# Projection of a fused decoder layer: transposes of two tiles in a row, more buffers of rotated heads, copies of values two tiles later

## The chip, the cores and the metric

The kernel runs on one core of one Trainium2 chip. The metric is the time of one execution in microseconds (us) on the device. Three executions of the kernel before gave 2437.64, 2438.04 and 2438.17 us; their median, 2438.04 us, is the time before.

## The reference

The input `x` has 64 sequences of 32 tokens with 512 features, 2048 tokens in all. Four layers add to it in turn. The first is attention with a paged cache:

```python
q = x @ Wq.T   # 32 heads of 128
k = x @ Wk.T   # 8 heads of 128
v = x @ Wv.T
q = rope(rmsnorm(q, q_norm_w), pos)
k = rope(rmsnorm(k, k_norm_w), pos)
# 512 cached keys by the block table, masked by cache_seqlens, and the 32 own
probs = softmax(q @ k_all.T * SCALE)
x = x + (probs @ v_all) @ Wo.T
```

Here `rmsnorm(t, w)` is `t * rsqrt(mean(t*t) + 1e-6) * w` over the 128 elements of a head, and `rope` turns the two halves of a head against each other: `[t1*cos - t2*sin, t2*cos + t1*sin]`. Three adapter layers of width 512 (one gated over eight experts, two with low-rank weights named by each sequence) follow. The change touches only the computation of q, k and v.

## The kernel before

The program has three stages, one after the other: `project` (the products with Wq, Wk and Wv, norm and rotation), `attend`, and `finish` (Wo and the three adapter layers). `project` writes q, k and v to DRAM (`q_spill`, `k_spill`, `v_spill`), and `attend` reads them back for one sequence at a time.

**Tiles of the projection.** The 6144 output columns are 12 slices of 512 (four heads), the tokens are 16 tiles of 128. That makes 192 products, counted by `n`. The order of the slices is: one slice of v (n = 0 to 15), eight of q and two of k (n = 16 to 175, 160 tiles in all), and the second slice of v (n = 176 to 191). Inputs and weights are each split in two fp32r halves, so a product is twelve matmuls of 512 columns into one PSUM bank (L728 to L730, three for each of the four 128-row chunks). Four banks `acc` rotate.

**What follows a product.** Each engine runs its own hand-written order, a loop over `n` that is fully unrolled. A q or k tile passes through these steps:

- ScalarE squares the bank (`square`, L568), VectorE sums the squares for each head (`total`, L685), ScalarE takes the root (L557), VectorE the reciprocal (`invert`, L673), and ScalarE scales the four heads out of the bank into `normed` (`drain`, L562, four activations). That frees the bank.
- VectorE multiplies with the straight table (`go_straight`, L666), GpSimd with the crossed one (`cross`, L498), and VectorE adds both into `roped` (`add`, L680). `roped` has two buffers.
- TensorE transposes the four heads of `roped` into one of two PSUM banks `flip` (`turn`, L738). ScalarE copies that bank to `stage` (`stage_turned`, L545). After four tiles SyncE stores the group of 1 MB (`store`, L424).

A tile of v has one copy from its bank to `stage` (`stage_values`, L552) and the store (L418).

**The order on each engine.** TensorE: the product of tile n, then the transposes of tile n - 3. ScalarE, in step n: the copy of turned tile n - 4, the root and the drain of tile n - 1, the square of tile n; in a slice of v the copy of tile n in place of the square. VectorE, in step n: straight product of n - 2, reciprocal of n - 1, sum of both products of n - 2, sum of squares of n. GpSimd: `cross` of n - 2, and at four tiles of every slice the split of a part of the next slice's weights (L458, L460).

**The waits that matter.** The product of n waits until the bank of n - 4 is drained (or, for v, copied). The transposes of a tile wait for its `roped` (`roped_done`), and for the copy of the tile two before it out of the same `flip` bank (`staged_qk`):

```python
def turn(n):
    m, i = qk_before(n), n % 2
    pe.wait_ge(roped_done, m + 1)
    at_least(pe, staged_qk, m - 1)
```

The first copy of a group of four waits until the group two before it, in the same half of `stage`, has been stored (`wait_stage`). SyncE issues in program order: the stores, and between the stores of the last slice the first loads for attention (`first_batch`, which waits for all stores of the eleven slices before, L370). GpSimd's first gathers of cached values (L138) wait for the same. The first scores of attention (L1008) wait until all but two of the copies of values are out, since they use those banks:

```python
if n == 0:
    pe.wait_ge(copied, NV * NT - 2)
```

Of the kernel before, what the change touches and what calls it, by code (L numbers as in the profile page):

```python
# [15 lines left out]
P = 128  # L16
# [4 lines left out]
NT = TOK // P  # L21
HQ, HK, HD = 32, 8, 128
# [10 lines left out]
HS = SLICE // HD  # L33
# [24 lines left out]
def at_least(engine, sem, value):  # L58

    if not (isinstance(value, int) and value <= 0):  # L60
        engine.wait_ge(sem, value)
# [166 lines left out]
def project(nc, block, sem, ident, seq_f, pages, page_row, in_page_i, key_index, q_t, k_t, v_c, v_named, wo_early, wo_start, stored, loads,  # L228
            x_t, w_qkv, q_norm_w, k_norm_w, inv_freq, block_table, seqlens, q_dram, k_dram, v_dram):


    MM_BANKS = 4
    ORDER = [NQ + NK, *range(NQ + NK), *range(NQ + NK + 1, NSL)]
    KIND = ["q" if i < NQ else "k" if i < NQ + NK else "v" for i in ORDER]
    TILES = NSL * NT
# [4 lines left out]
    with ExitStack() as ctx:  # L240
        def sb(name, shape, dt=F32):
            return ctx.enter_context(nc.sbuf_tensor(name, shape, dt))

        def part(buffer, start, shape, dt=F32):

            names = " ".join(f"d{i}" for i in range(len(shape) - 1))
            sizes = {f"d{i}": n for i, n in enumerate(shape[1:])}
            n = int(np.prod(shape[1:]))
            ap = buffer[:, start:start + n]
            ap = ap if dt == F32 else ap.bitcast(dt)  # L250
            return ap.rearrange(f"p ({names}) -> p {names}", **sizes)
# [21 lines left out]
        straight, crossed = {"q": tabs[0], "k": tabs[1]}, {"q": tabs[2], "k": tabs[3]}  # L273

        part_c = part(q_t[:, 0].rearrange("p g n -> p (g n)"), 0, [P, 2, HS, HD])
        roped = part(q_t[:, 1].rearrange("p g n -> p (g n)"), 0, [P, 2, HS, HD])

        x_hi = nc.alloc_sbuf_tensor_at("x_hi", [P, DC, TOK], F32R, offset=wo_start)
        stage = part(wo_flat, DC * TOK, [P, 2, QUARTER * SLICE])
# [4 lines left out]
        minus_norm = sb("minus_norm", [P, 2, HALF])  # L284
        squares = sb("squares", [P, 2, HS, HD])
        normed = sb("normed", [P, 2, HS, HD])

        angle, turns = (buf[:, :, :, :].rearrange("p i h d -> p (i h d)").rearrange("p (t n) -> p t n", n=HALF)
                        for buf in (squares, normed))
# [47 lines left out]
        flipped = sem("flipped")  # L337
# [3 lines left out]
        def kind(n):  # L341

            return KIND[n // NT] if 0 <= n < TILES else None

        def is_qk(n):

            return kind(n) in ("q", "k")
# [171 lines left out]
        @block.scalar  # L519
        def _(act):  # L520
            def upper(k):
                cols, q, raw = piece(k)
                if k < 2:
                    act.wait_ge(x_first, 16)
                else:
                    act.wait_ge(x_in[q % 2], 16 * (q // 2 + 1))
                nc.scalar.activation(x_hi[:, :, cols], x_raw[:, q % 2, :, raw], ACT.Copy).then_inc(x_hi_done, 1)

            def sine(i):
                act.wait_ge(angles_done, i + 1)  # L530
                nc.scalar.activation((sin, cos)[i], (reduced, angle)[i], ACT.Sin).then_inc(trig_done, 1)

            def wait_stage(n):
                if n % QUARTER == 0:
                    g = group_of(n)
                    at_least(act, stored[g % 2], 16 * (g // 2))

            def stage_of(n):
                t = n % QUARTER
                return stage[:, group_of(n) % 2, t * SLICE:(t + 1) * SLICE]  # L540

            def stage_turned(n):
                act.wait_ge(flipped, qk_before(n) + 1)
                wait_stage(n)
                nc.scalar.activation(stage_of(n).rearrange("p (b h s) -> p b h s", h=HS, s=S),  # L545
                                     flip[n % 2][:, :].rearrange("p (h b s) -> p b h s", h=HS, s=S), ACT.Copy)\
                    .then_inc(staged_qk, 1)

            def stage_values(n):
                act.wait_ge(mm_done, n + 1)  # L550
                wait_stage(n)
                nc.scalar.activation(stage_of(n), acc_of(n)[:, :], ACT.Copy).then_inc(staged_v, 1)  # L552

            def drain(n):
                m, i = qk_before(n), n % 2
                act.wait_ge(summed, m + 1)
                nc.scalar.activation(rms[:, i], sumsq[:, i], ACT.Sqrt, bias=eps[:, 0:1], scale=1.0 / HD)\  # L557
                    .then_inc(rooted, 1)
                act.wait_ge(rstd_done, m + 1)
                at_least(act, roped_done, m - 1)  # L560
                for h in range(HS):
                    last = nc.scalar.activation(normed[:, i, h], acc_of(n)[:, h * HD:(h + 1) * HD], ACT.Copy,  # L562
                                                scale=rstd[:, i, h:h + 1])
                last.then_inc(drained, 1)

            def square(n):
                act.wait_ge(mm_done, n + 1)
                nc.scalar.activation(squares[:, n % 2], acc_of(n)[:, :].rearrange("p (h d) -> p h d", d=HD),  # L568
                                     ACT.Square).then_inc(squared, 1)

            upper(0)
            for c in range(DC):
                act.wait_ge(w_first[c], 16)
                nc.scalar.activation(w_hi[:, 0, c], w_raw[:, 0, c], ACT.Copy).then_inc(w_hi_done, 1)
            for k in range(1, 4):
                upper(k)
            for n in range(TILES + 4):
                if is_qk(n - 4):
                    stage_turned(n - 4)
                if is_qk(n - 1):  # L580
                    drain(n - 1)
                if is_qk(n):
                    square(n)
                elif kind(n) == "v":
                    stage_values(n)
                if n in LATE:
                    upper(LATE[n])
                if n in SINES_AT:
                    sine(SINES_AT.index(n))

        @block.vector
        def _(dve):
# [82 lines left out]
            def add(n):  # L675
                m, i = qk_before(n), n % 2
                dve.wait_ge(straight_done, m + 1)
                dve.wait_ge(crossed_done, m + 1)
                at_least(dve, flipped, m - 1)
                nc.vector.tensor_tensor(roped[:, i], part_s[:, :, :], part_c[:, i], ALU.add)\  # L680
                    .then_inc(roped_done, 1)

            def total(n):
# [13 lines left out]
        @block.tensor  # L697
        def _(pe):
            pe.wait_ge(ident_done, 2)

            def first_tile():

                toks, bank = slice(0, P), acc_of(0)[:, :]
                pe.wait_ge(x_hi_done, 1)
                for c in range(DC):
                    pe.wait_ge(w_hi_done, c + 1)
                    pe.matmul(bank, x_hi[:, c, toks], w_hi[:, 0, c], start=c == 0, stop=False)
                pe.wait_ge(x_split, 1)
                for c in range(DC):
                    pe.matmul(bank, x_lo[:, c, toks], w_hi[:, 0, c], start=False, stop=False)  # L710
                pe.wait_ge(first_split, DC)
                for c in range(DC):
                    last = pe.matmul(bank, x_hi[:, c, toks], w_lo[:, 0, c], start=False, stop=c == DC - 1)
                last.then_inc(mm_done, 1)

            def multiply(n):
                s, t = n // NT, n % NT
                if t == 0:
                    split_wait(pe, s)
                if s == 0 and t in dict(PIECES):  # L720
                    pe.wait_ge(x_split, [lo for lo, _ in PIECES].index(t) + 1)
                if is_qk(n - MM_BANKS):
                    pe.wait_ge(drained, qk_before(n - MM_BANKS) + 1)
                elif n >= MM_BANKS:
                    pe.wait_ge(staged_v, v_before(n - MM_BANKS) + 1)
                bank, toks = acc_of(n)[:, :], slice(t * P, (t + 1) * P)
                for c in range(DC):
                    pe.matmul(bank, x_hi[:, c, toks], w_hi[:, s % 2, c], start=c == 0, stop=False)  # L728
                    pe.matmul(bank, x_hi[:, c, toks], w_lo[:, s % 2, c], start=False, stop=False)  # L729
                    last = pe.matmul(bank, x_lo[:, c, toks], w_hi[:, s % 2, c], start=False, stop=c == DC - 1)  # L730
                last.then_inc(mm_done, 1)

            def turn(n):
                m, i = qk_before(n), n % 2
                pe.wait_ge(roped_done, m + 1)
                at_least(pe, staged_qk, m - 1)
                for h in range(HS):
                    last = pe.transpose(flip[i][:, h * P:(h + 1) * P], roped[:, i, h], ident[:, :])  # L738
                last.then_inc(flipped, 1)

            first_tile()
            for n in range(1, TILES):
                multiply(n)
                if is_qk(n - 3):
                    turn(n - 3)

        return mm_done, staged_v

# [883 lines left out]
```

## Time and profile before

| | |
|---|---|
| median of three executions | 2438.04 us |
| the profiled execution, its own time | 2440.32 us |
| its span, first to last instruction | 2438.5 us |
| TensorE matmuls busy | 2395.5 us (98%) |
| VectorE busy | 1418.3 us (58%) |
| ScalarE busy | 1365.0 us (56%) |
| GpSimd busy | 769.9 us (32%) |
| mean granted TensorE clock | 0.996 |

Busy time is the time in which at least one instruction of an engine was running; matmuls overlap in the pipeline, and their ends are modelled. "Span" is one execution from its first to its last instruction. The projection fills about the first quarter of the span, attention the half behind it, and the adapter layers the last quarter. "Idle before, releaser" in a row says how long the engine had nothing to run before this instruction and whose work ended that.

### The profile page before, as it was taken

Reading aid. Unit: us, or ns where it says so; the run is one execution under the profiler, and the core shown is the slowest. Engines: PE = TensorE matmul, PEld = TensorE weight load, DVE = VectorE, ACT = ScalarE, POOL = GpSimd, SP = SyncE. Lnnn points to the kernel's source line nnn. Section 1 sums busy time; section 2 is a strip of 40 time slices with the busy share of each in tenths; the row PEclk is TensorE's granted clock in tenths of the full one; section 3 lists DMA queues with packets and bytes.
Section 4 is the critical chain, followed back from the end, with each engine's and each line's share of the span. In section 5 each row is a group of like instructions: output and inputs, shape, how many; then the busy total and the mean of one; then the engine's idle time right before and its main releaser. Section 6 shows DMA issues by size and latency. Waiting matters only on the chain.

```text
span 2438.5 us, 48070 instructions
## 1 busy us (share of the span) xinstructions
PE 2395.5 (98%) x14960; PEld 2060.7 (85%) x14960; DVE 1418.3 (58%) x3834; ACT 1365.0 (56%) x3340; POOL 769.9 (32%) x852
## 2 busy tenths in 40 slices
PE   8999999999999999999999999999999999999998
PEld 7877777777888989989999999999998788888886
DVE  5777777775366666666666666666665443443333
ACT  4777777776466666666666666666666222222221
POOL 5666666665122233332222222222222101111111
PEclk9999999999999999999999999999999999999999
DMA  5233332323998988998989999998886233333331
GB/s 207 71 115 100 92 104 87 104 87 116 327 343 286 286 282 286 287 288 283 293 282 299 292 291 288 286 296 289 293 289 231 83 99 102 100 106 93 101 104 46
DMA packets 390749, 488.55 MB, mean 200 GB/s; under 512 B 53536, under 2 KB 325152, under 8 KB 387616
## 3 DMA queue, kind: packets, MB, share of 16 engines
q1 hardware_dynamic: 353696, 351.89, 46.0%
q0 software_dynamic: 36864, 134.23, 16.5%
q8 instruction: 108, 1.77, 0.3%
q14 instruction: 81, 0.66, 0.1%
HBM read 397.89 MB, written 88.08 MB: 199 GB/s over the span
## 4 chain that ended last, share of the span: by engine, by line
PE 69%; POOL 10%; issue 8%; ACT 4%; DVE 4%; SPq 3%; DMA 2%; POOLq 0%; DVEq 0%; ACTq 0%
PE s_bank L1008 18%; PE o_bank L1020 16%; PE pt L1055 8%; POOL q_t L498 7%; PE proj L1502 4%; PE proj L1504 4%; PE proj L1503 4%; ACT normed L562 3%; POOL w_hi L458 2%; PE o_bank L1036 2%; POOL w_lo L460 1%; PE acc L728 1%; DVE probs L977 1%; PE acc L729 1%; PE acc L730 1%
## 5 line engine op out<-in xcount | busy, mean ns | idle before, releaser
L977 DVE CUSTOM_DVE_ANT_0 probs<-s_bank,mask 128x544 f32<-128x544 f32 x512 | 371.0, 725 | 428.6 <-PE s_bank L1008 427.9
L932 ACT ACTIVATE probs<-probs,neg_max 128x544 f32<-128x544 f32 x512 | 383.9, 750 | 407.9 <-DVE neg_max L977 407.9
L1008 PE MATMUL s_bank<-k_t,q_t 128*128 128x288 f32 (+1 forms) x2048 | 557.3, 395 | 6.7 <-DVE neg_max L977 2.5
L1020 PEld LDWEIGHTS o_bank<-p_t,v_c 128*128 128x128 f32 x4096 | 527.5, 192 | 29.2
L1020 PE MATMUL o_bank<-p_t,v_c 128*128 128x128 f32 x4096 | 540.0, 275 | 0.0
L1008 PEld LDWEIGHTS s_bank<-k_t,q_t 128*128 128x128 f32 x2048 | 349.1, 190 | 67.8 <-DVE neg_max L977 11.1
L138 POOL DMA_INDIRECT v_c<-in_v_rows,v_row x256 | 255.4, 998 | 301.2 <-PE o_bank L1020 260.6
L728 PE MATMUL acc<-w_hi,x_hi 128*128 128x512 f32 x764 | 314.9, 412 | 0.0
L1055 PE MATMUL pt<-ident,probs 128*128 128x128 f32 x2048 | 310.8, 274 | 0.0
L498 POOL TENSOR_TENSOR q_t<-normed,v_c 128x256 f32<-128x256 f32 x320 | 248.8, 798 | 182.3 <-ACT normed L562 180.3
L904 ACT ACTIVATE p_t<-pt 128x512 f32<-128x512 f32 x512 | 295.8, 578 | 10.3 <-PE pt L1055 1.2
L729 PE MATMUL acc<-w_lo,x_hi 128*128 128x512 f32 x764 | 301.4, 395 | 0.0
L730 PE MATMUL acc<-w_hi,x_lo 128*128 128x512 f32 x764 | 300.2, 393 | 0.0
L958 DVE TENSOR_SCALAR probs<-probs,inv_sum 128x512 f32<-128x512 f32 x512 | 245.7, 480 | 0.0
L1055 PEld LDWEIGHTS pt<-ident,probs 128*128 128x128 f32 x2048 | 238.1, 142 | 7.8
L562 ACT ACTIVATE normed<-acc,k_t 128x128 f32<-128x128 f32 x640 | 182.5, 368 | 106.8 <-DVE k_t L673 106.8
L134 POOL TENSOR_TENSOR v_row<-page_row,in_page_i 128x4 int32<-128x4 int32 x64 | 12.6, 198 | 634.1 <-PE o_bank L1020 625.7
L685 DVE TENSOR_REDUCE k_t<-squares 128x4 f32<-128x512 f32 x160 | 109.7, 686 | 141.8 <-ACT squares L568 141.8
L1284 POOL TENSOR_TENSOR up_lo<-up,up_hi 128x512 fp32r<-128x512 f32 x32 | 41.2, 1288 | 430.4 <-ACT up_hi L1319 430.4
L730 PEld LDWEIGHTS acc<-w_hi,x_lo 128*128 128x128 f32 x764 | 143.8, 188 | 33.3
L728 PEld LDWEIGHTS acc<-w_hi,x_hi 128*128 128x128 f32 x764 | 143.8, 188 | 26.4
L729 PEld LDWEIGHTS acc<-w_lo,x_hi 128*128 128x128 f32 x764 | 144.4, 189 | 25.5
(154 smaller groups left out, 3440.2 us busy)
## 6 DMA issues: line engine op xcount, KB each, us to landing
k_t<-in_k_pages SPq DMA_DIRECT2D x1024, 128.0 KB
q_spill<-wo_early SPq DMA_DIRECT2D x32, 1024.0 KB, 5.2
q_t<-q_spill SPq DMA_DIRECT2D x64, 512.0 KB
o_spill<-o_t SPq DMA_DIRECT2D x64, 512.0 KB, 5.2
raw<-o_spill SPq DMA_DIRECT2D x64, 512.0 KB, 3.5
k_t<-in_w_qkv SPq DMA_DIRECT2D x11, 1024.0 KB, 8.1
v_spill<-wo_early SPq DMA_DIRECT2D x8, 1024.0 KB, 7.2
k_spill<-wo_early SPq DMA_DIRECT2D x8, 1024.0 KB, 5.1
```

What stands on the lines that cost most here:

```text
L138: pool.indirect_dma_start(out=v_c[:, par, c], out_offset=None, in_=v_rows[:, :], in_offset=bass.IndirectOffsetOnAxis(ap=v_row[:, par, c:c ...
L498: last = nc.gpsimd.tensor_mul(part_c[:, i, :, lo:lo + HALF], normed[:, i, :, hi:hi + HALF], cr[:, t, lo:lo + HALF].unsqueeze(1).broadcast_ ...
L562: last = nc.scalar.activation(normed[:, i, h], acc_of(n)[:, h * HD:(h + 1) * HD], ACT.Copy, scale=rstd[:, i, h:h + 1])
L728: pe.matmul(bank, x_hi[:, c, toks], w_hi[:, s % 2, c], start=c == 0, stop=False)
L729: pe.matmul(bank, x_hi[:, c, toks], w_lo[:, s % 2, c], start=False, stop=False)
L730: last = pe.matmul(bank, x_lo[:, c, toks], w_hi[:, s % 2, c], start=False, stop=c == DC - 1)
L904: nc.scalar.activation(p_t[:, i].rearrange("p c n -> p (c n)"), pt[i][:, :], ACT.Copy).then_inc(pt_out, 1)
L932: nc.scalar.activation(probs[:, j % SLOTS_P], probs[:, j % SLOTS_P], ACT.Exp, scale=-1.0, bias=neg_max[:, j % 2:j % 2 + 1], accum_out=row_ ...
L977: nc.vector.tensor_tensor_reduce(out=probs[:, j % SLOTS_P], in0=s_run, in1=mask[:, par], scale=-SCALE, scalar=3.0e38, op0=ALU.add, op1=ALU ...
L1008: last = pe.matmul(s_bank[:, columns].rearrange("p (s t) -> p s t", t=PSIZE), q_t[:, par, g], k_t[:, par, slots, g], start=True, stop=True)
L1020: last = pe.matmul(o_of(n), v_c[:, par, c, g * HD:(g + 1) * HD], p_t[:, i, c], start=g < QUAD and c == 0, stop=False)
L1055: last = pe.transpose(pt[i][:, c * ROWS:(c + 1) * ROWS], probs[:, n % SLOTS_P, c * P:(c + 1) * P], ident[:, :])
```

## The change

- TensorE issues the transposes of two tiles one after the other, behind every second product: after the product of an even n those of n - 5 and n - 4. Before, those of n - 3 stood behind every product.
- `roped` has four buffers in place of two, in memory of its own rather than inside `q_t`; VectorE's sum waits for the transposes of the tile four before it, not two before.
- ScalarE copies turned tile n - 6 in step n, not n - 4.
- In the second slice of v, ScalarE copies tile n - 2 in step n, not n.

```diff
+    ROPED = 4
...
-        roped = part(q_t[:, 1].rearrange("p g n -> p (g n)"), 0, [P, 2, HS, HD])
...
+        roped = sb("roped", [P, ROPED, HS, HD])
...
             for n in range(TILES + 4):
-                if is_qk(n - 4):
-                    stage_turned(n - 4)
+                if is_qk(n - 6):
+                    stage_turned(n - 6)
                 if is_qk(n - 1):
                     drain(n - 1)
                 if is_qk(n):
                     square(n)
-                elif kind(n) == "v":
+                elif kind(n) == "v" and n < NT:
                     stage_values(n)
+                if kind(n - 2) == "v" and n - 2 >= NT:
+                    stage_values(n - 2)
...
-                at_least(dve, flipped, m - 1)
-                nc.vector.tensor_tensor(roped[:, i], part_s[:, :, :], part_c[:, i], ALU.add)\
+                at_least(dve, flipped, m - ROPED + 1)
+                nc.vector.tensor_tensor(roped[:, n % ROPED], part_s[:, :, :], part_c[:, i], ALU.add)\
                     .then_inc(roped_done, 1)
...
-                    last = pe.transpose(flip[i][:, h * P:(h + 1) * P], roped[:, i, h], ident[:, :])
+                    last = pe.transpose(flip[i][:, h * P:(h + 1) * P], roped[:, n % ROPED, h], ident[:, :])
...
             for n in range(1, TILES):
                 multiply(n)
-                if is_qk(n - 3):
-                    turn(n - 3)
+                if n % 2 == 0:
+                    for m in (n - 5, n - 4):
+                        if is_qk(m):
+                            turn(m)
```

TensorE, behind a product late in the q and k tiles, before (each row is an instruction or several alike, with the semaphores that it waits for; `flip0` and `flip1` are the banks of the transposes, `acc` those of the products, and the memory called `q_t` holds `roped` here):

```order
L730 MATMUL acc1<-w_hi,x_lo 128x512
L738 MATMUL flip0<-ident,q_t 128x128 [waits staged_qk,roped_done]
L738 MATMUL flip0<-ident,q_t 128x128 x3
L728 MATMUL acc2<-w_hi,x_hi_67 128x512 [waits drained]
L729 MATMUL acc2<-w_lo,x_hi_67 128x512
```

The same place in the changed program, behind an even product:

```order
L733 MATMUL acc0<-w_hi,x_lo 128x512
L741 MATMUL flip1<-ident,roped 128x128 [waits staged_qk,roped_done]
L741 MATMUL flip1<-ident,roped 128x128 x3
L741 MATMUL flip0<-ident,roped 128x128 [waits staged_qk,roped_done]
L741 MATMUL flip0<-ident,roped 128x128 x3
L731 MATMUL acc1<-w_hi,x_hi_67 128x512 [waits drained]
```

Eight transposes now stand between two products, in two groups that each wait for themselves, and the next boundary between products has none.

ScalarE, from the square of the last k tile (n = 175) on, before:

```order
L568 ACTIVATE squares<-acc3 128x512 [waits mm_done]
L545 ACTIVATE wo_early<-flip0 128x512 [waits stored1,flipped]
L557 ACTIVATE k_t<-k_t 128x4 [waits summed]
L562 ACTIVATE normed<-acc3,k_t 128x128 [waits roped_done,rstd_done]
L562 ACTIVATE normed<-acc3,k_t 128x128 x3
L552 ACTIVATE wo_early<-acc0 128x512 [waits stored0,mm_done]
L545 ACTIVATE wo_early<-flip1 128x512 [waits flipped]
L552 ACTIVATE wo_early<-acc1 128x512 [waits mm_done]
L545 ACTIVATE wo_early<-flip0 128x512 [waits flipped]
L552 ACTIVATE wo_early<-acc2 128x512 [waits mm_done]
L545 ACTIVATE wo_early<-flip1 128x512 [waits flipped]
L552 ACTIVATE wo_early<-acc3 128x512 [waits mm_done]
```

And in the changed program:

```order
L569 ACTIVATE squares<-acc3 128x512 [waits mm_done]
L546 ACTIVATE wo_early<-flip0 128x512 [waits flipped]
L558 ACTIVATE k_t<-k_t 128x4 [waits summed]
L563 ACTIVATE normed<-acc3,k_t 128x128 [waits roped_done,rstd_done]
L563 ACTIVATE normed<-acc3,k_t 128x128 x3
L546 ACTIVATE wo_early<-flip1 128x512 [waits flipped]
L546 ACTIVATE wo_early<-flip0 128x512 [waits stored1,flipped]
L553 ACTIVATE wo_early<-acc0 128x512 [waits stored0,mm_done]
L546 ACTIVATE wo_early<-flip1 128x512 [waits flipped]
L553 ACTIVATE wo_early<-acc1 128x512 [waits mm_done]
L546 ACTIVATE wo_early<-flip0 128x512 [waits flipped]
L553 ACTIVATE wo_early<-acc2 128x512 [waits mm_done]
```

Here `wo_early` is the memory of `stage`. The copy that follows the last square is that of turned tile 172 before, and of 170 in the changed program; up to the last drain the kinds of operations and their order are the same.

## Rows read from the trace of the kernel before

**Rows 1.** Windows view, steady part of the projection: busy time of each engine, clock, DMA.
```profile
72.00:610.00 538.00, 529.53 (x2573) 422.70 (x2572) 373.01 (x626) 381.64 (x1102) 348.84 (x398) 1.00 0.33 98
```

**Rows 2.** Waits, 60 to 600 us: engine, line, waited for; us, times, longest.
```profile
DVE k_t L685 <- ACT squares L568: 130.8, 159, 1.7
ACT normed L562 <- DVE k_t L673: 106.8, 160, 0.8
ACT k_t L557 <- DVE k_t L685: 43.3, 159, 0.8
```

**Rows 3.** Source L568 (squares): count, duration in ns, first and last start; its waits.
```profile
L568 ACT ACTIVATE squares<-acc x160: 597/614/620, 58.0 to 590.7; 128x512 f32<-128x512 f32 x160
...
  PE acc L730: 2.1, 1
```

**Rows 4.** Timeline of ScalarE: start us, us, engine, line, operation, idle before.
```profile
299.35 0.61 ACT L568 ACTIVATE squares<-acc 128x512 f32<-128x512 f32 x1
299.82 0.62 ACT L545 ACTIVATE wo_early<-flip 128x512 f32<-128x512 f32 x1
300.71 0.30 ACT L557 ACTIVATE k_t<-k_t 128x4 f32<-128x4 f32 x1 [0.27 <-DVE k_t L685]
301.65 1.14 ACT L562 ACTIVATE normed<-acc,k_t 128x128 f32<-128x128 f32 x4 [0.65 <-DVE k_t L673]
302.67 0.61 ACT L568 ACTIVATE squares<-acc 128x512 f32<-128x512 f32 x1
```

**Rows 5.** Timeline of VectorE, the same tile.
```profile
299.99 0.69 DVE L685 TENSOR_REDUCE k_t<-squares 128x4 f32<-128x512 f32 x1 [1.06 <-ACT squares L568]
300.60 0.94 DVE L666 TENSOR_TENSOR k_t<-normed,v_c 128x512 f32<-128x512 f32 x1
301.45 0.17 DVE L673 RECIPROCAL k_t<-k_t 128x4 f32<-128x4 f32 x1
```

**Rows 6.** Timeline of TensorE: first and last matmul of a product, turn, next product.
```profile
299.94 0.48 PE L728 MATMUL acc<-w_hi,x_hi 128*128 128x512 f32 x1
...
302.57 0.40 PE L730 MATMUL acc<-w_hi,x_lo 128*128 128x512 f32 x1
302.81 0.60 PE L738 MATMUL flip<-ident,q_t 128*128 128x128 f32 x4
303.17 0.48 PE L728 MATMUL acc<-w_hi,x_hi 128*128 128x512 f32 x1
303.48 0.39 PE L729 MATMUL acc<-w_lo,x_hi 128*128 128x512 f32 x1
```

**Rows 7.** Lines view, 0 to 620 us: busy us, mean ns, idle before, releaser.
```profile
L738 PE MATMUL flip<-ident,q_t 128*128 128x128 f32 x640 | 98.5, 276 | 8.5 <-DVE q_t L680 8.0
```

**Rows 8.** Timeline of TensorE: the first product behind the turn that follows product 176.
```profile
591.25 0.48 PE L728 MATMUL acc<-w_hi,x_hi 128*128 128x512 f32 x1
```

**Rows 9.** Timeline of ScalarE: last square, two copies of turned tiles, copies 188, 189.
```profile
590.74 0.61 ACT L568 ACTIVATE squares<-acc 128x512 f32<-128x512 f32 x1
591.22 0.62 ACT L545 ACTIVATE wo_early<-flip 128x512 f32<-128x512 f32 x1
...
598.05 0.59 ACT L545 ACTIVATE wo_early<-flip 128x512 f32<-128x512 f32 x1
...
629.65 1.09 ACT L552 ACTIVATE wo_early<-acc 128x512 f32<-128x512 f32 x2 [6.30 <-DMA v_spill<-wo_early]
```

**Rows 10.** Timeline of SyncE's queue: last k stores, first load for attention, v store.
```profile
588.54 10.50 SPq L424 DMA_DIRECT2D k_spill<-wo_early  x2
...
604.48 0.35 SPq L119 DMA_DIRECT2D k_t<-k_spill  x1
...
618.19 0.43 SPq L418 DMA_DIRECT2D v_spill<-wo_early  x1
```

**Rows 11.** Source L424, stores of q and k: issue to landing.
```profile
DMA to landing us min/median/max: 5.0/5.1/6.6
```

**Rows 12.** Timeline of TensorE: first scores of attention.
```profile
633.55 1.08 PE L1008 MATMUL s_bank<-k_t,q_t 128*128 128x288 f32 x4
```

## The prediction

> **What bounds the kernel now.** I looked first for who paces the projection. The page gives TensorE as 98% busy, and in the steady part of the projection its clock is granted in full and it is busy for 529.53 of 538 us [rows 1]. That suggests TensorE, but its busy time is modelled, so I went on to the waits.
>
> TensorE waits in its turns (the four transposes of a tile) for VectorE's sum, L680 [rows 7]. Look at the other side: does the chain that ends in this sum ever wait for TensorE? ScalarE squares each of the 160 q and k tiles; it waited for a product once, 2.1 us at the first tile [rows 3]. All its other idle time there is for VectorE: for the reciprocal 160 times, for the sum of squares 159 times, and VectorE's sum of squares in turn waits for the squares 159 times [rows 2]. The copies L545 have no wait in that list. So ScalarE and VectorE run in a ring of their own, about a tile behind TensorE.
>
> One turn of the ring: square at 299.35, sum of squares at 299.99, straight product at 300.60, reciprocal at 301.45, drain at 301.65, next square at 302.67 [rows 4, 5]. The steps are 0.64, 0.61, 0.85, 0.20 and 1.02 us, together 3.32 us. The copy of a turned tile (0.62 us from 299.82) lies between square and root, in the shadow of the sum of squares, and ends 0.27 us before the root starts [rows 4]. Over all tiles the ring takes (590.7 - 58.0) / 159 = 3.350 us a tile [rows 3].
>
> TensorE alone would be faster: from the first matmul of a product, 299.94, to that of the next, 303.17, it is 3.23 us for twelve matmuls and a turn without a wait [rows 6]. The difference, 0.12 us on 159 tiles, 19 us, is what TensorE loses. It shows as waits for L680 [rows 7] (8.0 us before matmuls, more before weight loads), but their length is set by the ring.
>
> **The change, part by part.**
>
> *Transposes in pairs.* No instruction goes; 80 of 160 changes between products and transposes go. What does one cost? The last matmul of a product starts at 302.57, the second of the next at 303.48; less two pitches of 0.23 us (a product's twelve starts, 299.94 to 302.57, with the long first one, below, taken off) the turn costs 0.45 us [rows 6]. Four transposes that take 0.60 us with 0.276 us for one start 0.11 us apart [rows 6, 7], so 0.44 us are the transposes, and a change costs 0.01 us: 0.8 us for 80. Bounds: nothing, and 0.08 us each (what the first product matmul behind a turn takes beyond 0.23 us: 303.17 to 303.48), 6 us. I take the small end, as the pitch accounts for the rest. Either way it comes off an engine that the ring paces, and is worth nothing here. The Trainium skill (TensorE: Matmul & The Clock Gate, section Back-to-back issue gap) gives about 81 ns for each matmul of 128 columns in a sustained stream with its weight loads; by that, four would take an estimated 0.32 us, the other 0.12 us would be the change, and 80 fewer would take 10 us off TensorE's work. The trace shows 0.11 us inside a group, and the measurement decides.
>
> *Later transposes.* They no longer wait for L680: the sum of the tile four behind is out long before. But look what is late next. The second turn of a pair, tile n - 4, needs its `flip` bank empty, and ScalarE copies tile n - 6 out of it at the head of step n, behind the square of n - 1. That copy starts 0.48 us and ends 1.1 us after the square [rows 4]. TensorE, which now reaches its turn 0.1 to 0.3 us after this square (302.81 against 302.67 here [rows 4, 6]), would start the second turn 0.6 to 0.75 us after it. So it waits there, for L545 in place of L680, and is pinned to the same ring. Each pair costs it 6.46 us of work against 6.70 us of the ring, so some 0.24 us of waits a pair remain, again 19 us in all.
>
> Does the new wait close a ring through TensorE that is slower? From the second turn (1.15 us after the square of n - 1), turn 0.45 us and product 2.78 us end product n + 1 at 4.4 us; its square is due at 6.7 us. Product n + 2 ends at 7.2 us, its square is due at 10.0 us. Margin over 2 us: no.
>
> *Four buffers.* VectorE's add has no wait for `flipped` now and gets none: zero. Order and kinds of ScalarE's operations up to the last drain are unchanged: ring unchanged, 3.350 us.
>
> *The end of the k tiles.* Here something moves onto the path. (a) TensorE: before, it starts product 177 at 591.25, with the turns of 174 and 175 still to come [rows 8]. After, the turn of 172 must wait for the copy of 170, the one from 591.22 to 591.84 [rows 9]; with 0.05 us to notice and 0.45 us for the turn, product 177 starts at 592.35, with three turns to come. That is 1.1 + 0.45 = 1.55 us later at the end of the last product.
>
> (b) The last k store. Before, the copy of tile 175 runs at 598.05 and ends at 598.64 [rows 9]. After, its turn stands behind product 180: 592.35 + 4 products of 2.78 us + 2 turns of 0.45 us = 604.4, the turn until 604.8, the copy until 605.4. It is 6.8 us later. On that store hang, in SyncE's queue, the first loads of attention (604.48), behind them the store of v tiles 180 to 183 (618.19), which lands at 629.6 and lets ScalarE copy tiles 188 and 189 (629.65, two in 1.09 us) [rows 9, 10]; and on copy 189 hangs the first score (630.75, with the score at 633.55 behind the last product: 2.8 us in hand [rows 12]). Shifted by 6.8 us, copy 189 is out at 637.55. The score then starts at 637.6 and not at 635.1: 4.0 us later than before.
>
> Bounds of (b): at best the chain is absorbed and only the 1.55 us of (a) stay. At worst the store lands as late as the slowest, 6.6 us after its issue [rows 11] and not 5.8 (598.64 to 604.48), and the first v store, issued 0.6 us behind it and not 2.8, leaves 0.7 us more of its transfer in front of the loads: 5.5 us. I take 4.3: the shift of rows 9 and 10 plus a little of the second. The Trainium skill (DMA: Bandwidth & Descriptors, the cost table) has about 2.0 us plus bytes over 436 GB/s for a transfer; for 1 MB an estimated 4.4 us. With it in place of 5.8 the sum would be 2.9 us; the trace never shows less than 5.0 [rows 11].
>
> *Copies of v two tiles later.* They follow the turned copies in the order, and keep TensorE's bank waits: product 180 needs copy 176, which waits for the store of the group that ends with tile 171. Its copy now follows the last drain, one ring step after the last square: 590.74 + 3.33 = 594.07, and ends at 594.7; the store lands 5.1 us later, copy 176 is out at 600.4, and TensorE is there at 601.6. Product 184 needs copy 180, behind the store of (b): 605.4 + 5.8 + 0.6 = 611.8 against 613.1. No wait, with 1.2 us in hand.
>
> **Sum.** 0 (ring) + 0 (changes) + 4.3 (end) us. Against the profiled execution (span 2438.5, its own time 2440.32 us) that is 2444.6; against the median of 2438.04 us, which the measurement will be compared with, 2442.3 us, or +0.18%. A difference under 0.2% (4.9 us) is about what a measurement of this kernel cannot tell from none.
>
> **Rivals.**
> 1. *The delay at the end is mostly absorbed* (the first loads or the store land earlier than by shift, the 2.8 us in hand grow): between 1.5 and 3 us, 2440.0. For it: SyncE's queue is partly its own issue time. Against: all first loads and gathers start from the same store.
> 2. *Slower*: a store of 1 MB takes over 6.3 us (601.6 less the 0.6 us copy, from 594.7), so product 180 waits for copy 176; that delays the turn and store of tile 175, the first loads, and product 184 likewise. With 7.2 us per store, 0.9 us at each of the two waits, and 1.4 us more for the last k store itself: 4.3 + 0.9 + 0.9 + 1.4 = 7.5, 2445.5 us. It decides from 6.3 us on; the slowest of 40 took 6.6 [rows 11].
> 3. *TensorE paces after all*, and the waits for L680 vanish: 19 us less, plus 1.5 for (a): 2420.5. Against it: one wait for a product in 160 squares.
> 4. *The change between products and transposes is what costs* (the skill's pitch), and TensorE paces: 10 us less, 2428. It needs rival 3's condition too, and a pitch that the trace does not show.
> 5. *The change leaves the trace as it was* but for small shifts of ScalarE's ring (other memory for `roped`, PSUM accesses apart): 1% of a ring step, 0.03 us on 159 tiles, is 5 us either way.
>
> **How the numbers follow.** Forecast 0.48, rival 1 0.20, rival 2 0.16, rival 3 0.05, rival 4 0.03, rival 5 0.08. Faster by over 0.2%: rivals 3, 4 and a third of 5, 0.10. Slower by over 0.2% is over 2442.9: rival 2, a third of the forecast and a third of 5, 0.35. Same: the rest, 0.55. The range leaves out rivals 3 and 4 and the far ends: 2437.5 to 2446.5 us; the forecast's own is 2441 to 2444.
>
> **What would show it.** Squares 3.35 us apart, and no wait of ScalarE for products: the ring. TensorE's turns waiting for L546 (the copy) and no longer for the sum: the new pin. Eight transposes 0.11 us apart, 0.89 us a pair. The last copy of a turned tile at 605, the first load of attention at 611, the first score near 638. A square pitch near 3.23 us, or a first score before 620, would make the prediction wrong; a first score at 635 would be rival 1, waits of a product for copies L553 rival 2.

## The result, and the profile after

| | median, us | executions | ratio to before (95%) |
|---|---|---|---|
| before | 2437.26 | 6, 2435.57 to 2438.17 | |
| changed | 2446.40 | 6, 2442.93 to 2448.56 | 1.0033 (1.0022 to 1.0044) |

The changed kernel is 9.1 us slower by the medians; the ratio says 0.33%. The forecast was 2442.3 with a range up to 2446.5: slower was right, but the forecast size was half of the measured one. The profiled execution is the fastest of the six (2442.93 us, span 2441.1); the others lie up to 5.6 us above it. The profiled execution of the kernel before took 2440.32 us, more than any of the six in the table. So the two traces lie only 2.6 us apart, and they show less than the medians' loss.

The pace of the projection did not change. The squares of the changed kernel (view of the source line; the line numbers have moved by one to five) run from 57.3 to 590.1, 3.351 us a tile, and again waited for a product once; compare [rows 3]:

```profile
L569 ACT ACTIVATE squares<-acc x160: 597/615/620, 57.3 to 590.1; 128x512 f32<-128x512 f32 x160
...
  PE acc L733: 2.1, 1
```

Its waits between 60 and 600 us (engine, line, waited for; us, times, longest), to be read beside [rows 2, 7]:

```profile
ACT normed L563 <- DVE k_t L676: 106.9, 160, 0.8
ACT k_t L558 <- DVE k_t L688: 44.4, 159, 0.8
PEld flip L741 <- issue: 24.9, 78, 1.0
...
PE flip L741 <- ACT wo_early L546: 3.4, 18, 0.8
```

ScalarE waits for VectorE as before, to 1.2 us. TensorE's waits for the sum are gone. In their place stand 78 waits of weight loads (PEld), about one for each pair, which the profile mostly puts down to nothing ("issue") and 18 times to the copy L546. The timeline of TensorE and ScalarE at one pair shows what they are:

```profile
298.62 0.62 ACT L569 ACTIVATE squares<-acc 128x512 f32<-128x512 f32 x1
...
301.95 0.61 ACT L569 ACTIVATE squares<-acc 128x512 f32<-128x512 f32 x1
302.43 0.62 ACT L546 ACTIVATE wo_early<-flip 128x512 f32<-128x512 f32 x1
```

```profile
302.31 0.39 PE L733 MATMUL acc<-w_hi,x_lo 128*128 128x512 f32 x1
302.54 1.29 PE L741 MATMUL flip<-ident,roped 128*128 128x128 f32 x8
303.58 0.48 PE L731 MATMUL acc<-w_hi,x_hi 128*128 128x512 f32 x1
```

The eight transposes take 1.04 us from first start to next product. In the run after_ring below, where nothing holds them up, the same takes 0.79 us. The 0.25 us more are a pause in the middle of the pair, before its second turn, whose bank is being copied from 302.43 to 303.05. The timeline from 303.16 on shows the second turn alone:

```profile
303.20 0.63 PE L741 MATMUL flip<-ident,roped 128*128 128x128 f32 x4
```

It starts 0.14 us after the copy's end. In 73 pairs of the steady part this distance is 0.14 or 0.15 us each time. So it is the copy that holds the pairs, also where the profile says "issue". The pause in the middle of the pair is 0.29 us in the median of the 73.

The place of the loss is the end of the k tiles. ScalarE there (compare [rows 9]):

```profile
590.14 0.61 ACT L569 ACTIVATE squares<-acc 128x512 f32<-128x512 f32 x1
...
604.44 0.60 ACT L546 ACTIVATE wo_early<-flip 128x512 f32<-128x512 f32 x1 [2.64 <-PE flip L741]
...
635.93 2.06 ACT L553 ACTIVATE wo_early<-acc 128x512 f32<-128x512 f32 x4 [11.62 <-DMA v_spill<-wo_early]
```

SyncE's queue (compare [rows 10]; the first row's two stores begin at 594.11 and 605.06):

```profile
594.11 11.32 SPq L425 DMA_DIRECT2D k_spill<-wo_early  x2
...
610.31 0.35 SPq L119 DMA_DIRECT2D k_t<-k_spill  x1
...
625.96 0.43 SPq L419 DMA_DIRECT2D v_spill<-wo_early  x1
```

TensorE at the first scores (compare [rows 12]):

```profile
637.16 1.78 PE L1013 MATMUL s_bank<-k_t,q_t 128*128 128x288 f32 x4 [2.50 <-ACT wo_early L553]
639.88 2.18 PE L1013 MATMUL s_bank<-k_t,q_t 128*128 128x288 f32 x4 [0.94 <-DVE neg_max L982]
```

The last copy of a turned tile starts 6.4 us later than before, the first load of attention 5.8 us, the copies of v tiles 188 and on 6.3 us, the first scores 3.6 us, all close to the forecast (604.8, 611, 637.6). The first scores' rows show what was not forecast: four score matmuls take 2.18 us and not 1.18. The windows view (columns: stretch, us, busy us and count of PE, PEld, DVE, ACT, POOL, granted clock, DMA share, GB/s) gives the reason, first the kernel before, then the changed one:

```profile
630.00:660.00 30.00, 27.45 (x182) 23.43 (x181) 17.21 (x60) 17.73 (x39) 0.23 (x1) 1.00 0.79 279
```

```profile
630.00:660.00 30.00, 25.35 (x124) 19.73 (x123) 12.53 (x43) 13.25 (x28) 0.00 (x0) 0.83 0.76 267
```

The granted clock is at its lower level (1.2 GHz, half of the full one) for 10.2 us of this stretch, from 637.55 on. Behind it the sixth exponential of attention starts at 653.17 in place of 645.94: the 3.6 us have become 7.2.

### The profile page after: what moved, and what is told of

Same layout as the page of the kernel before. It is cut to its first block, busy times and chain, and to the rows that moved or that the text cites. A ratio compares the mean times of both kernels' runs of the same rounds, so it can differ in the third digit from the quotient of the medians.

```text
span 2441.1 us, 48070 instructions
## 1 busy us (share of the span) xinstructions
PE 2397.4 (98%) x14960; PEld 2066.3 (85%) x14960; DVE 1419.0 (58%) x3834; ACT 1364.2 (56%) x3340; POOL 770.0 (32%) x852
## 4 chain that ended last, share of the span: by engine, by line
PE 70%; POOL 10%; issue 7%; ACT 5%; DVE 4%; SPq 2%; DMA 2%; POOLq 0%; DVEq 0%; ACTq 0%
PE s_bank L1013 19%; PE o_bank L1025 17%; PE pt L1060 9%; POOL q_t L499 7%; PE proj L1507 4%; PE proj L1509 4%; PE proj L1508 4%; ACT normed L563 3%; PE o_bank L1041 2%; POOL w_hi L459 2%; POOL w_lo L461 1%; DVE probs L982 1%; PE wide L1549 1%; PE wide L1550 1%; PE slim L1538 1%
## 5 line engine op out<-in xcount | busy, mean ns | idle before, releaser
L731 PE MATMUL acc<-w_hi,x_hi 128*128 128x512 f32 x764 | 307.5, 402 | 0.0
L1289 POOL TENSOR_TENSOR up_lo<-up,up_hi 128x512 fp32r<-128x512 f32 x32 | 41.2, 1287 | 429.0 <-ACT up_hi L1324 429.0
```

## The experiments

Since executions start their projection up to 2 us apart, the places below are measured in each profile from the last square (590.74 before), which marks the end of the ring's work. The last two columns are medians and ratios of all executions; the others are from one profile each. The runs after_wo, before_wo and both_wo stand under 7 and 8.

| kernel | squares, us a tile | last square to first scores | first scores to sixth exponential | median, us | ratio (95%) |
|---|---|---|---|---|---|
| before | 3.350 | 42.8 | 12.4 | 2437.3 | |
| changed | 3.351 | 47.0 | 16.0 | 2446.4 | 1.0033 (1.0022 to 1.0044) |
| v_copies_late | 3.354 | 42.8 | 12.4 | 2436.8 | 0.9998 (0.9989 to 1.0007) |
| late_last_turn | 3.353 | 45.1 | 12.5 | 2441.7 | 1.0020 (1.0011 to 1.0029) |
| prompt_tail | 3.351 | 44.8 | 12.4 | 2440.7 | 1.0012 (1.0003 to 1.0021) |
| single_four | 3.357 | 41.2 | 12.4 | 2438.2 | 1.0006 (0.9997 to 1.0015) |
| fill_gap | 3.354 | 47.9 | 12.5 | 2445.4 | 1.0027 (1.0018 to 1.0036) |
| before_ring | 3.221 | 45.7 | 13.6 | 2420.3 | 0.9929 (0.9916 to 0.9943) |
| after_ring | 3.194 | 49.3 | 15.5 | 2418.7 | 0.9928 (0.9914 to 0.9941) |
| both | 3.194 | 46.5 | 12.4 | 2418.4 | 0.9923 (0.9911 to 0.9935) |

**1. Who sets the pace: before_ring.**

```diff
             for n in range(NT, TILES + 2):
-                if is_qk(n - 2):
-                    go_straight(n - 2)
                 if is_qk(n - 1):
                     invert(n - 1)
                 if is_qk(n - 2):
+                    go_straight(n - 2)
                     add(n - 2)
```

> The kernel before with one edit on VectorE: in each step the reciprocal of tile n - 1 is issued ahead of the straight product of n - 2, not behind it. Ring theory (ScalarE and VectorE pace the projection, 3.35 us a tile, and the reciprocal waits 0.45 us for the straight product in it): the ring alone would take about 2.95 us, so TensorE paces with 3.23 us a tile; squares 3.23 us apart, waits of ScalarE's squares for products appear, waits of TensorE for L680 go, 19 us less: 2419 us. Rival (TensorE's work and its waits for the sum are the bound of themselves): the sum L680 is not earlier, at most 1 us of difference, 2438.

Source view of its squares:

```profile
L568 ACT ACTIVATE squares<-acc x160: 597/600/617, 56.6 to 568.7; 128x512 f32<-128x512 f32 x160
...
  PE acc L729: 22.7, 107
```

3.221 us a tile in place of 3.350, 107 waits of ScalarE for products in place of one, and 17 us less. Not an instruction was taken from TensorE. The ring between ScalarE and VectorE set the pace of the kernel before, whose TensorE was 98% busy by the page of its profile.

**2. Pairs where TensorE sets the pace: after_ring.** The same edit on the changed kernel.

> The changed kernel with the same edit on VectorE (reciprocal ahead of the straight product). Now TensorE paces, so pairs of turns are measured against single ones where it counts. Ring theory with turns of 0.44 us either way: 3.22 us a tile; the late last k store still delays the first scores by 2.2 us and lets the clock fall (3.6 us): 4 to 6 us above the kernel before with this edit, some 2424 us. Rival (a change between products and transposes costs 0.12 us, so pairs save 10 us): 4 us below the kernel before with this edit, 2415 us, and two tiles take 6.3 us rather than 6.46.

The squares run from 57.5 to 565.3:

```profile
L569 ACT ACTIVATE squares<-acc x160: 598/615/623, 57.5 to 565.3; 128x512 f32<-128x512 f32 x160
```

That is 507.8 us where before_ring takes 512.1. Ahead of the last of these products TensorE has issued 155 turns in after_ring and 156 in before_ring, one turn fewer (0.45 us). The other 3.9 us, on 78 changes between products and transposes that are gone, are 0.05 us each. The timelines say the same: two tiles from product to product in after_ring, 299.56 to 305.97 with the pair's eight transposes,

```profile
299.56 0.48 PE L730 MATMUL acc<-w_hi,x_hi 128*128 128x512 f32 x1
...
305.18 1.03 PE L740 MATMUL flip<-ident,roped 128*128 128x128 f32 x8
305.97 0.48 PE L730 MATMUL acc<-w_hi,x_hi 128*128 128x512 f32 x1
```

6.41 us, and one tile in before_ring,

```profile
300.82 0.48 PE L727 MATMUL acc<-w_hi,x_hi 128*128 128x512 f32 x1
...
303.69 0.60 PE L737 MATMUL flip<-ident,q_t 128*128 128x128 f32 x4
304.05 0.48 PE L727 MATMUL acc<-w_hi,x_hi 128*128 128x512 f32 x1
```

3.23 us, or 6.46 for two. So pairs save TensorE work, but under half of the 0.12 us each that the rival needs. In the profiles this is given back at once: the last matmul of the products starts at 611.1 in after_ring and 614.2 in before_ring, and both start their first scores near 614.5, after_ring with 3.07 us of waiting before them. The two are not apart in time (2418.7 and 2420.3 us): the first theory expected 4 to 6 us more, the rival 4 us less, and neither came true. Part of it is the clock. The first theory counted its fall against after_ring alone, but before_ring's profile has one too, 3.4 us from 618.97, though no pause of TensorE near it is over 1 us:

```profile
616.45 1.18 PE L1007 MATMUL s_bank<-k_t,q_t 128*128 128x288 f32 x4 [0.94 <-DVE neg_max L976]
618.46 1.72 PE L1007 MATMUL s_bank<-k_t,q_t 128*128 128x288 f32 x4 [0.82 <-DVE neg_max L976]
```

**3. The end of the k tiles, undone: prompt_tail.** The core of the edit to the changed kernel (TensorE; ScalarE copies tiles 171 to 175 in one step):

```diff
-                if n % 2 == 0:
-                    for m in (n - 5, n - 4):
+                end = NT + QKS
+                pairs = {end + 1: (end - 3, end - 2), end + 2: (end - 1,)}
+                for m in pairs.get(n, (n - 5, n - 4) if n % 2 == 0 else ()):
```

> The changed kernel, except behind the last k product: the turns of tiles 173 and 174 follow product 177, that of 175 follows product 178 (not 178 and 180), and ScalarE copies tiles 171 to 175 one after the other before the first copy of v. Theory (the loss is the late last k store, which delays the first scores and then lets the clock fall): last copy of a turned tile near 600 us, first scores at about 635 with no wait for the copy L553 and no slow clock behind them, time 1.5 us above before, some 2439 us; against the changed kernel 6 to 8 us less. Rival (the loss is spread over the projection, through the paired turns): no change against the changed kernel, 2446. Rival (attention starts late because of the copies of v two tiles later): those are kept, so again 2446.

ScalarE in it:

```profile
599.92 0.60 ACT L546 ACTIVATE wo_early<-flip 128x512 f32<-128x512 f32 x1 [2.57 <-PE flip L743]
...
631.48 1.09 ACT L553 ACTIVATE wo_early<-acc 128x512 f32<-128x512 f32 x2 [5.70 <-DMA v_spill<-wo_early]
```

The copy at 599.92 was forecast for 600. The copies at 631.48 are out before the last product (635.97 less 0.23), no wait stands at the first scores, the clock is granted in full up to 660 us. It takes 5.7 us less than the changed kernel (6 to 8 were expected), and the intervals do not meet. Some 3.5 us above before remain, against 1.5 expected. Its profile has a wait of 2.85 us for queries at 713.2, twice that of before, although its last k store is not late, and 3.4 us of slow clock behind it. Its first scores start 2.0 us later than before against the last square; the prediction's step (a) had 1.55.

**4. The end of the k tiles, done alone: v_copies_late and late_last_turn.** v_copies_late is the kernel before with only the change's edit to `stage_values`. late_last_turn is that with the last turn moved, and its copy on ScalarE moved to match (TensorE's part of the edit):

```diff
-                if is_qk(n - 3):
+                last_qk = NT + QKS - 1
+                if is_qk(n - 3) and n - 3 < last_qk:
                     turn(n - 3)
+                if n == last_qk + 5:
+                    turn(last_qk)
```

> The kernel before with the copies of the second slice of v two tiles later, alone. Theory: they follow the turned copies that were late anyway and the last k store keeps its time (598.7), first scores at 633.5; 2437 us, no difference. Rival (the change's loss is in these copies): slower by 4 us or more.

> The kernel before, single turns three tiles behind, two roped buffers, with the copies of v two tiles later, and the one turn of the last k tile moved from behind product 178 to behind product 180. Theory (the late last k store is what costs): last copy of a turned tile near 604, first load of attention near 609, first scores near 636 in place of 633.5, slow clock likely behind them; 2441 to 2444 us. Rival (the pairs, or the four buffers, are what costs): no change to the copies of v alone, 2437 us.

The late copies of v cost nothing: 42.8 us from the last square to the first scores, as before. One turn of 160, moved by two products, costs 5 us. TensorE in late_last_turn:

```profile
636.98 1.16 PE L1016 MATMUL s_bank<-k_t,q_t 128*128 128x288 f32 x4 [2.16 <-ACT wo_early L552]
...
695.63 1.18 PE L1016 MATMUL s_bank<-k_t,q_t 128*128 128x288 f32 x4 [2.54 <-DMA q_t<-q_spill]
```

2.16 us of waiting at the first scores, and another 2.54 us for the queries of the fourth sequence. Waits for queries that reach the matmuls add up to 4.1 us in this profile, and to 1.7 us before (the longest 1.48). No slow clock followed here, though the idle stretch was almost as long as the changed kernel's.

**5. The lag without the pairs: single_four.**

```diff
-                if n % 2 == 0:
-                    for m in (n - 5, n - 4):
-                        if is_qk(m):
-                            turn(m)
+                if is_qk(n - 4):
+                    turn(n - 4)
```

> The changed kernel with single turns: the turn of tile n - 4 behind every product (no pairs), its copy in step n of ScalarE for tile n - 5; four buffers and the copies of v two tiles later are kept. Theory: the turn waits neither for the sum nor for the copy, TensorE runs up to 2.3 us further ahead of the ring (which stays at 3.35 us a tile); the last turn follows product 179, its copy ends near 599, no wait at the first scores, which start at about 632; 1.5 to 2 us below the kernel before, 2436 us. Rival (what hurts is four buffers elsewhere in memory or the late copies of v, not the pairs): as slow as the changed kernel, 2446. Rival (pairs are worth their changes saved): slower than the changed kernel apart from the end.

From the last square to the first scores it is 1.6 us shorter than before, as the reading said. But in this profile the squares run 0.007 us a tile slower and began 0.5 us later, which takes the gain back. 2438.2 us is no difference from before, where 2436 was expected. Four buffers and the late copies of v are in it, so neither is a cause of the loss. The other half of the edit, not shown, lets ScalarE copy turned tile n - 5 in step n.

**6. The idle stretch, filled: fill_gap.**

```diff
                 par, g = j // HK, j % HK
+                if isinstance(n, int) and n == 0:
+                    for _ in range(24):
+                        pe.transpose(o_banks[3][:, 0:P], ident[:, :], ident[:, :])
```

> The changed kernel with 24 transposes of the identity, into a bank that nobody reads, between the last product and the first scores. They leave out nothing of the computation and take about 2.6 us of the 2.9 us in which TensorE had nothing to do there. Clock theory (the idle stretch at the first scores is what lets the granted clock fall to 0.5 for 10 us behind it): the first scores start where they did, near 637.2, no slow stretch between 630 and 660 us, the sixth exponential 3.6 us earlier; 2443 us. Rival (the slow clock there has another cause, such as the waits between the first scores): the slow stretch stays, 2446.5 us.

Its timeline of TensorE and a window behind the first scores:

```profile
638.15 1.15 PE L1016 MATMUL s_bank<-k_t,q_t 128*128 128x288 f32 x4 [0.76 <-ACT wo_early L553]
...
696.88 1.20 PE L1016 MATMUL s_bank<-k_t,q_t 128*128 128x288 f32 x4 [3.24 <-DMA q_t<-q_spill]
```

```profile
630.00:660.00 30.00, 26.70 (x167) 22.70 (x166) 14.27 (x50) 14.87 (x32) 0.00 (x0) 1.00 0.79 281
690.00:710.00 20.00, 16.76 (x119) 15.14 (x118) 9.27 (x32) 9.55 (x23) 2.31 (x3) 0.91 1.05 377
```

The slow clock behind the first scores is gone in this profile, and the sixth exponential comes 2.6 us earlier than in the changed kernel (650.6 against 653.2), although the first scores start 0.9 us later against the last square. But TensorE then runs into the loads: 3.24 us of waiting at 696.88, with 3.4 us of slow clock from 697.92 on. The time, 2445.4 us where 2443 was expected, is not clear of the changed kernel's. One reading is that the slow clock at the first scores partly covered a wait that comes some 60 us later; no run tests this.

**7. Less traffic behind the first scores: after_wo and before_wo.** The six 1 MB loads of Wo, in the sequences 1 to 3 of attention, are moved to the sequences 2 to 5 (counted from 0):

```diff
-        WO_WITH = [range(0, 0), range(0, 2 * HS, HS), range(2 * HS, 4 * HS, HS), range(4 * HS, WO_EARLY, HS)]
+        WO_WITH = [range(0, 0), range(0, 0), range(0, HS, HS), range(HS, 2 * HS, HS), range(2 * HS, 4 * HS, HS),
+                   range(4 * HS, WO_EARLY, HS)]
...
             emit(1)
-            with sp.Fori(2, PAIRS) as p:
+            emit(2)
+            with sp.Fori(3, PAIRS) as p:
```

> The changed kernel with the six loads of Wo (1 MB each, into wo_early) moved from the sequences 1, 2 and 3 of attention to 2, 3, 4 and 5 (one, one, two, two). Theory (behind the first scores, the late last k store also leaves less time for the loads of the third to fifth sequence, which wait for memory traffic with those 1 MB loads): TensorE's wait for the query load near 716 us (1.05 us in the changed kernel's profile, 1.5 to 3.3 us in its relatives) goes; 1 to 3 us less than the changed kernel, 2444. The wait for the copy before the first scores and the slow clock behind it stay. Rival (that traffic does not matter): 2446.

> The kernel before with the same edit to the loads of Wo. Theory: its one wait for the query load (1.48 us at 709.7) goes, first scores unchanged at 633.5; 1.5 us less, 2436 us. Rival: the waits move to the fifth and sixth sequence, no difference.

The theory failed: 2446.9 us, ratio 1.0039 (1.0025 to 1.0053), and 2438.2 us, 1.0007 (0.9997 to 1.0017). The waits near 710 us are gone, but they moved to a later sequence, as the rival for before_wo said (it named the fifth and sixth; counted by the scores, it is the start of the seventh). In after_wo the wait of 1.05 us at 716.63 went and this one, the longest of two, came:

```profile
754.35 1.19 PE L1015 MATMUL s_bank<-k_t,q_t 128*128 128x288 f32 x4 [1.43 <-DMA q_t<-q_spill]
```

and before_wo waits longer than before did, with a slow clock (3.4 us from 749.19) again:

```profile
749.30 2.18 PE L1010 MATMUL s_bank<-k_t,q_t 128*128 128x288 f32 x4 [2.75 <-DMA q_t<-q_spill]
```

**8. The best version: both and both_wo.** both is prompt_tail with the edit of before_ring, both_wo has the moved loads of Wo as well.

> The changed kernel with the reciprocal ahead of the straight product on VectorE, and with the turns and copies behind the last k product at once (as in the run prompt_tail). Theory: TensorE paces, two tiles take 6.41 us as in the run after_ring, the last product ends at 611.3, the first scores follow at once, 3 us earlier than in after_ring and in before_ring and with no slow clock there; 3 us below the kernel before with the edit on VectorE, 2416 us. Rival (pairs gain nothing): as the kernel before with that edit, 2419.5 us.

> The run both (pairs, reciprocal first, prompt turns at the end of the k tiles) with the same edit to the loads of Wo. Theory: the wait of 3.34 us near 690 and the slow clock of 3.4 us behind it go, 3 to 5 us less than in the run both: 2414 us. Rival: as the run both, 2418 us.

both takes 2418.4 us (2416 expected), both_wo 2416.9 us, ratio 0.9914 (0.9900 to 0.9928; 2414 expected). Their first scores start at 612.1 and 611.6, some 2.5 us ahead of before_ring, but a wait for queries has followed in each: 3.34 us in both near 690, and in both_wo 38 us later,

```profile
727.65 2.18 PE L1017 MATMUL s_bank<-k_t,q_t 128*128 128x288 f32 x4 [3.43 <-DMA q_t<-q_spill]
```

All four kernels with the reciprocal first are 0.7 to 0.9% faster than the kernel before, and over 1% faster than the changed one. Among them, no difference is clear of their intervals: the edit of one line's place is what counts.

## Why the prediction was right, and where not

The measured 2446.4 us lies 0.1 us inside the range, and that is luck. The mechanism was right, but the top of the range rests on slow stores (rival 2), which did not occur, and not on what made up the rest of the loss.

*The bound.* Right, and shown by before_ring: ScalarE and VectorE's ring paced the projection. Its gain was forecast as 19 us and measured 17.

*Transposes in pairs.* Where the ring paces, they gain nothing: squares at 3.351 us. Mis-sized was the price of a change between products and transposes: taken at the small end, 0.01 us, it measured 0.05, inside the bounds of 0 and 0.08. The estimate from the Trainium skill (TensorE: Matmul & The Clock Gate, section Back-to-back issue gap) made it 0.12 us and 10 us in all; after_ring, where it would count, saved 3.9 us. Neither changed the sum.

*Later transposes.* Right: the wait moved from the sum to the copy, and it is the forecast 0.24 us a pair (0.29 us in the median). Two details were off. The first turn was forecast 0.1 to 0.3 us behind the square and starts 0.59 us behind it. And the time from the copy's end to the turn, taken as 0.05 us from no row, measured 0.14.

*Four buffers, late copies of v.* Zero each, as v_copies_late and single_four show.

*The end of the k tiles.* Mechanism right, shown from both sides: late_last_turn brings over half of the delay into a kernel without pairs, and prompt_tail takes it out of the kernel with them. Against the last square the first scores are 4.2 us later (4.0 by the sum, before its allowance).

*The sum.* This is the step that failed: it stopped at the first scores and took their delay for the whole. It has no term for the granted clock, which fell behind the wait and cost 3.6 us in the profile. The sum was 4.3 us, the loss 9.1. Waits for queries in attention are not in the sum either, but they do not explain the loss. Where they reach matmuls they add up to 1.7 us before and 1.1 in the changed kernel, so they are no part of what its profile loses. They are longer in late_last_turn (4.1) and fill_gap (3.2), but also in prompt_tail (2.9), whose store is not late, so the late store is not shown to be their cause.

*How much of the loss is clock.* The mean granted clock is recorded for every execution. It is 0.9938 on average over the six of the changed kernel, and 0.9959 over the 67 executions of the kernel before that ran beside the experiments. A lower clock goes with a longer time in one and the same kernel: of those 67, the 44 at 0.996 took 2437.0 us on average, the 14 at 0.995 took 2439.8. Over all executions of the thirteen kernels, compared within each kernel, it is 1.9 us for each 0.001. By that, an estimate, 0.0021 less clock is 4.0 us. That leaves 5.1 us, near the 4.3 of the sum. This is a correlation: waits can lower the clock as well as lengthen the time, so the two parts are not cleanly apart.

*Rival 2* had the right size for the wrong reason. It wanted a store of over 6.3 us, with products waiting for copies of v. The copy of tile 176 waited 4.7 us for its store, but no wait of a product stands in the list, and the k stores landed after 5.0 to 5.7 us.

*Still open.* What makes the clock fall in one execution and not in another. In the trace of the changed kernel 1.1 us of the 7.2 come back within attention, and 3.5 us behind it, 2.1 of them at the change to the adapter layers, where the stretch of slow clock is shorter than in the profile of before, and 1.4 near the end. The mean granted clock is 0.993 to 0.994 in the five other executions and 0.995 in the profiled one, so they probably had more of such stretches; there is no profile of them. And late_last_turn takes 4.7 us less than the changed kernel, though their intervals overlap a little. Against the last square its first scores are 1.9 us earlier; its higher mean clock (0.9948) gives another 1.9 us by the same estimate. The remaining 0.9 us is within the noise.

## What to carry to other kernels

A TensorE that is 98% busy and waits now and then may still be paced by others: look whether the engines that feed it ever wait for it. If they don't, find their ring and shorten that; rearranging TensorE's own work only moves its waits. When a change puts a step later at the end of a stage, follow everything queued behind that step into the next stage, and do not stop at the first wait.

## What the runs showed of the hardware

- The granted clock fell to half behind the first scores in some profiles and not in others, and the length of TensorE's pause before them does not sort them: 10.2 us of slow clock with a pause of 2.50 us (the changed kernel), 6.8 us with 1.84 us (after_wo), 3.4 us with none over 1 us (before_ring), none with 2.16 us (late_last_turn). In the changed kernel the slow stretch cost 3.6 us, more than the pause itself.
- fp32 transposes of 128 columns start 0.11 us apart in groups of four and of eight. A change to fp32r matmuls of 512 columns and back costs 0.05 us (before_ring and after_ring).
- A turn held up by the copy of its bank starts 0.14 to 0.15 us after the copy's end. The profile puts most of these waits down to "issue" (78 waits of weight loads, 24.9 us) and names the copy in 18 pairs only (3.4 us); the releaser had to be found by comparing start times.
